# A graph layer on one core: the first product by one level of Strassen's scheme

## Chip, cores and metric

The kernel runs on one core of a Trainium2 chip. The metric is the time of one execution on the device in microseconds, as the median of several runs.

## What is computed

`x` is 50000 x 512 in fp32, `src` and `dst` are 25000 edges sorted by `dst`, `W1` and `W2` are 512 x 512.

```python
agg = jax.ops.segment_sum(x[src], dst, num_segments=N_NODES)
h = x + agg
h = jax.nn.relu(h @ W1 + b1)
h = h @ W2 + b2
x = _layernorm(x + jax.nn.relu(h), axis=-1)
```

## The kernel before

**Groups.** The 50000 nodes are cut into groups of 512 (four tiles of 128 rows): 97 full ones and a last one of 3 tiles of 112 rows. `for_groups` runs `body(g)` for groups 0 and 1, then a hardware loop over 2 to 95, then two more written out. The five engines each have a program of their own; they meet at semaphores alone, so each engine works strictly in the order in which its `body` is written, and a wait holds up all that stands behind it on that engine.

**Precision.** Every fp32 operand of a product is split in two fp32r parts, `hi` (a cast, on ScalarE) and `lo` (the fp32 value less `hi`, on VectorE), and `product` (L832) issues three matmuls, hi x hi, hi x lo and lo x hi, each from 128 rows of weights loaded just ahead of it.

**One group, TensorE** (`body`, from L893). `first_product` (L865) runs for each quarter m of the 512 outputs over four k: 48 matmuls of 512 columns, with `W1` stationary and the transposed h moving. `aggregate(0)` (L845) adds the neighbours of the next group's first 256 nodes into `ps_hT`: for each window of 128 edges, 8 matmuls of 256 columns, gathered rows against a one-hot matrix. Every half group ("side") has one base window; where more edges end in it there are further ones, under an `If` on a count that each engine loads to a register (`further_windows`, L248; `value_load`). `second_product` (L880) runs for tiles 0, 1 and 2 with 12 matmuls of 512 columns each, then `aggregate(1)`, then tile 3.

**One group, the others.** ScalarE: `hidden` (L493) makes relu(first product + b1) twice, as `hid_hi` (L501) and back in PSUM (L502), from which VectorE makes `hid_lo` (L722). `seed_hT` (L474) copies the transposed x to PSUM as the start of the sum, `drain_hT` (L484, L712) splits the sum h in `hT_hi` and `hT_lo`, `seed_g2` (L505) puts b2 in PSUM, `normalise` (L511) scales four tiles of `rows`, and `store` (L520) issues the output's DMA. VectorE: `place` (L689) builds the one-hot matrix and the gathered rows' lo part, `residual` (L725) adds relu(second product) to x, `statistics` and `mean_and_variance` follow, one tile at a time. GpSimd: `norm_factors` (L407) makes the standard deviation's inverse, `gather` (L401) gathers the edges' rows. SyncE issues the loads. `rows` holds RING = 4 groups of x.

`wait_alone` (L230) puts a wait into an instruction of its own.

## Time and profile before

| what | value |
|---|---|
| median of 3 runs | 2535.51 us (2535.13 to 2535.69) |
| the profiled execution: its time | 2535.0 us |
| the profiled execution: its span | 2533.2 us |
| granted TensorE clock, mean | 0.996 |
| TensorE matmuls | 98% of the span, 11749 instructions |
| TensorE weight loads (beside the matmuls) | 81% |
| ScalarE, VectorE, GpSimd | 61%, 57%, 23% |
| DMA | 153 GB/s over the span |

The span is the profiler's time from the first to the last instruction; the execution's own time lies 1.8 us above it. A row of the trace gives the start of an instruction in us from the start of the span, then how long it took; a matmul's 0.39 us is its way through the array, and the next one starts long before it ends, so its pace is the distance of the starts. "x4" marks rows merged into one, whose time is from the first start to the last end. In brackets stands the engine's idle time before the instruction and what ended it.

### The profile page before, as it was taken

What the parts mean: (1) busy time and instruction counts of PE and PEld (TensorE: products, weight loads), DVE (VectorE), ACT (ScalarE), POOL (GpSimd) and SP (SyncE); (2) the same over time, 40 slices, a digit from 0 to 9 for tenths busy, and PEclk for the clock granted to TensorE, in tenths of its full rate; (3) what the DMA queues carried; (4) which work ended last, traced back from release to release, by engine and by line L of the source; (5) the groups of instructions that cost most, each with busy time, mean ns of one, the idle gap of its engine ahead of it and who ended that gap; (6) DMA issues with size and microseconds to landing.
All of it is one profiled execution on the core that took longest, in us unless ns stands there. A gap on an engine that the chain in (4) does not pass through costs nothing.

```text
span 2533.2 us, 51523 instructions
## 1 busy us (share of the span) xinstructions
PE 2487.1 (98%) x11749; PEld 2055.6 (81%) x11750; DVE 1436.2 (57%) x2952; ACT 1545.3 (61%) x2641; POOL 575.9 (23%) x990
## 2 busy tenths in 40 slices
PE   5999999999999999999999999999999999999998
PEld 4888888888888888888888888888888888888886
DVE  5666656556555555555555555555555555555554
ACT  3555666656666666666666666666666666666664
POOL 4332222222222212112121121211212112121121
...
DMA packets 186846, 386.87 MB, mean 153 GB/s; under 512 B 54664, under 2 KB 54664, under 8 KB 174240
## 3 DMA queue, kind: packets, MB, share of 16 engines
...
q8 instruction: 12, 0.20, 0.0%
HBM read 284.23 MB, written 102.83 MB: 153 GB/s over the span
## 4 chain that ended last, share of the span: by engine, by line
PE 97%; DMA 1%; issue 1%; DVE 1%; SPq 0%; ACT 0%; POOL 0%; DVEq 0%; POOLq 0%; ACTq 0%
PE ps_g L830 87%; PE ps_hT L830 10%; DMA side_more_gath<-in_x,side_more_rec 0%; DMA side_more_rec<-by_dst 0%; DMA following<-in_edges 0%; DVE side_more_lo L702 0%; PE ps_g L807 0%; SPq L337 0%; SPq L332 0%; ACT side_more_hi L472 0%; ACT rows L517 0%; DVE hT_lo L716 0%; DVE uses_row L687 0%; ACT hT_hi L491 0%; ACT ps_hT L482 0%
## 5 line engine op out<-in xcount | busy, mean ns | idle before, releaser
L830 PE MATMUL ps_g<-hT_hi,w_hi 128*128 128x512 f32 x1568 | 620.3, 396 | 1.4 <-DVE hT_lo L716 1.4
L830 PE MATMUL ps_g<-w_hi,hid_hi 128*128 128x512 f32 x1564 | 620.7, 397 | 0.0
L830 PE MATMUL ps_g<-hT_hi,w_lo 128*128 128x512 f32 x1568 | 620.6, 396 | 0.0
L830 PE MATMUL ps_g<-hT_lo,w_hi 128*128 128x512 f32 x1568 | 619.7, 395 | 0.0
L830 PE MATMUL ps_g<-w_hi,hid_lo 128*128 128x512 f32 x1564 | 617.6, 395 | 0.0
L830 PE MATMUL ps_g<-w_lo,hid_hi 128*128 128x512 f32 x1564 | 614.8, 393 | 0.0
L501 ACT ACTIVATE hid_hi<-ps_g,b_col 128x512 fp32r<-128x512 f32 x392 | 270.0, 689 | 503.6 <-PE ps_g L830 503.6
L722 DVE TENSOR_TENSOR hid_lo<-ps_g,hid_hi 128x512 fp32r<-128x512 f32 x392 | 269.4, 688 | 505.6 <-ACT ps_g L502 505.6
L732 DVE SCALAR_TENSOR_TENSOR rows<-ps_g,rows 128x512 f32 (+1 forms) x391 | 270.4, 692 | 314.9 <-PE ps_g L830 212.0
L491 ACT CAST hT_hi<-ps_hT 128x512 fp32r<-128x512 f32 x392 | 211.2, 594 | 374.9 <-PE ps_hT L830 374.9
L423 POOL TENSOR_TENSOR inv_std<-var_eps,minus_half 128x4 f32<-128x4 f32 x98 | 102.1, 1042 | 1346.5 <-DVE var_eps L751 1346.5
L830 PEld LDWEIGHTS ps_g<-hT_hi,w_hi 128*128 128x128 f32 x1568 | 295.2, 188 | 72.7 <-DVE hT_lo L716 1.6
L830 PEld LDWEIGHTS ps_g<-hT_hi,w_lo 128*128 128x128 f32 x1568 | 295.2, 188 | 71.4
L830 PEld LDWEIGHTS ps_g<-hT_lo,w_hi 128*128 128x128 f32 x1568 | 295.2, 188 | 71.2
L830 PEld LDWEIGHTS ps_g<-w_hi,hid_lo 128*128 128x128 f32 x1564 | 293.5, 188 | 73.2
L830 PEld LDWEIGHTS ps_g<-w_lo,hid_hi 128*128 128x128 f32 x1564 | 294.1, 188 | 62.8
L830 PEld LDWEIGHTS ps_g<-w_hi,hid_hi 128*128 128x128 f32 x1564 | 293.9, 188 | 60.3
L716 DVE TENSOR_TENSOR hT_lo<-ps_hT,hT_hi 128x512 fp32r<-128x512 f32 x392 | 251.9, 684 | 127.4 <-ACT hT_hi L491 127.4
L517 ACT ACTIVATE rows<-rows,shift,inv_std (+1 forms) x391 | 296.5, 806 | 10.0 <-POOL shift L429 10.0
L405 POOL DMA_INDIRECT side_base_gath<-in_x,side_base_rec x196 | 214.4, 1094 | 360.5 <-issue 313.4
L739 DVE BATCH_NORM_STATS2 stats<-rows 128x6 f32 (+1 forms) x391 | 270.3, 691 | 42.9 <-DVE rows L732 4.3
L502 ACT ACTIVATE ps_g<-ps_g,b_col 128x512 f32<-128x512 f32 x392 | 255.8, 652 | 0.0
...
## 6 DMA issues: line engine op xcount, KB each, us to landing
xT_in<-in_xT SPq DMA_DIRECT2D x98, 1024.0 KB, 5.5
rows<-in_x SPq DMA_DIRECT2D x97, 1024.0 KB, 6.8
out<-rows ACTq DMA_DIRECT2D x97, 1024.0 KB, 4.3
...
rows<-in_W SPq DMA_DIRECT2D x2, 1024.0 KB, 8.1
side_more_rec<-by_dst SPq DMA_DIRECT2D x91, 1.0 KB, 2.7
side_more_gath<-in_x,side_more_rec POOLq DMA_INDIRECT x91, 5.5
```

The source lines that it names most:

```text
L405: nc.gpsimd.indirect_dma_start(out=w.gath[:, :], out_offset=None, in_=x, in_offset=bass.IndirectOffsetOnAxis(ap=w.rec[:, 0:1], axis=0), bo ...
L423: link(1, nc.gpsimd.tensor_tensor(y, v, minus_half[0:r, 0:n], ALU.pow))
L491: nc.scalar.copy(hT_hi[:, 2 * i:2 * i + 2, s * UNIT:(s + 1) * UNIT], ps_hT[i][:, :]).then_inc(hT_hi_ready, 1)
L501: nc.scalar.activation(hid_hi[:, m, 0:c], b[:, 0:c], ACT.Relu, bias=b1_col[:, m:m + 1])
L502: nc.scalar.activation(b[:, 0:c], b[:, 0:c], ACT.Relu, bias=b1_col[:, m:m + 1]).then_inc(hid_hi_ready, 1)
L517: nc.scalar.activation(y, y, ACT.Identity, bias=shift[0:r, j:j + 1], scale=inv_std[0:r, j:j + 1]).then_inc(normed, 1)
L716: nc.vector.tensor_tensor(hT_lo[:, at[0], at[1]], ps_hT[i][:, :].rearrange("p (k n) -> p k n", k=2), hT_hi[:, at[0], at[1]].bitcast(F32), ...
L722: nc.vector.tensor_tensor(hid_lo[:, m, 0:c], ps_g1[BANK_OF[m]][:, 0:c], hid_hi[:, m, 0:c].bitcast(F32), ALU.subtract).then_inc(hid_lo_read ...
L732: nc.vector.scalar_tensor_tensor(y, ps_g2[BANK_OF[t]][0:r, :], 0.0, y, ALU.max, ALU.add).then_inc(g2_read, 1)
L739: nc.vector.bn_stats(stats[0:r, t, :], rows[0:r, slot(g, t), :]).then_inc(res_step, 1)
L830: return nc.tensor.matmul(out_, a, b, start=start, stop=stop, skip_group_check=True)
```

## The change

The product of `W1` and h is taken by one level of Strassen's scheme (Winograd's form): both are cut in quarters (256 x 256 of `W1`; 256 inputs x 256 nodes of h), and four blocks of the result, C11, C12, C21 and C22, are sums of seven products M1 to M7 of a quarter or a sum of quarters of each. The sums of `W1` are made once at the start, on GpSimd. Those of h (T1 = B12 - B11, T2 = B22 - T1, T3, T4) are made in each group, T1 and T2 on VectorE from PSUM, T3 and T4 on GpSimd from SBUF; each of the seven operands is then split in hi and lo. One product is `strassen`: 12 matmuls of 256 columns. The seven take the place of `first_product`'s 48 matmuls of 512 columns. Some of the sums over products are left to PSUM's accumulation (M1 + M2 in bank X; M1, M6, M7 and M4 in bank Y), with copies from bank to bank on ScalarE (`seed_y`, `seed_z`), and others are added by VectorE (`keep_m5`, `sum_c12`, `sum_c22`). The second product's tile 3 is put off: it runs in two halves within the next group's first product. `rows` holds 2 groups in place of 4, `xT_in` one load per side, and the last group's first product has 512 columns instead of 336.

TensorE:

```diff
+            def strassen(g, m_no, bank, fresh):
+
+                j = A_OF[m_no]
+                for m in range(2):
+                    for k in range(2):
+                        at = slice(m * P, (m + 1) * P)
+                        b = slice(k * UNIT, (k + 1) * UNIT)
+                        last = product(ps_c[bank][:, m * UNIT:(m + 1) * UNIT], w1_hi[:, j, k, at], w1_lo[:, j, k, at],
+                                       op_hi[:, j, b], op_lo[:, j, b], fresh and m == 0 and k == 0, k == 1)
+                last.then_inc(m_done, 1)
...
             def body(g, shape, then, after, first_group=False):
                 if then:
                     n = further_windows(pe, g + 1)
-                for m in range(K):
-                    first_product(g, shape, m)
+                free(g, C11)
+                pe.wait_ge(op_lo_ready, 5 * g + LO11)
+                strassen(g, M1, X, True)
+                free(g, C22)
+                pe.wait_ge(op_lo_ready, 5 * g + LO_T1)
+                strassen(g, M5, W, True)
+                pe.wait_ge(op_lo_ready, 5 * g + LO21)
+                pe.wait_ge(y_seeded, 2 * (g + 1))
+                strassen(g, M2, X, False)
+                pe.wait_ge(op_lo_ready, 5 * g + LO_T2)
+                strassen(g, M6, Y, False)
+                if not first_group:
+                    second_product(g - 1, FULL, 3, (0, 1))
+                pe.wait_ge(z_seeded, g + 1)
+                strassen(g, M3, Z, False)
+                pe.wait_ge(t3_lo_ready, g + 1)
+                strassen(g, M7, Y, False)
+                if not first_group:
+                    second_product(g - 1, FULL, 3, (2, 3))
+                pe.wait_ge(c22_ready, g + 1)
+                pe.wait_ge(t4_lo_ready, g + 1)
+                strassen(g, M4, Y, False)
                 if then:
                     aggregate(0, g + 1, n)
-                second_product(g, shape, 0)
-                second_product(g, shape, 1)
-                second_product(g, shape, 2)
+                second_product(g, shape, 0, range(K))
+                second_product(g, shape, 1, range(K))
                 if then:
                     aggregate(1, g + 1, n)
-                second_product(g, shape, 3)
+                second_product(g, shape, 2, range(K))
```

`second_product(g, shape, t, part)` is as before but runs over the k in `part` and seeds and waits tile by tile; there are two banks `ps_g2` in place of three.

ScalarE:

```diff
+            def drain_first(g):
+                act.wait_ge(sides[0].base.agg_done, g + 2)
+                for i, b, r in ((0, B11, r11), (1, B21, r21)):
+                    nc.scalar.copy(op_hi[:, b], ps_hT[i][:, :]).then_inc(op_hi_ready, 1)
+                    nc.scalar.copy(r, ps_hT[i][:, :]).then_inc(raw_ready, 1)
+            def drain_second(g):
+                act.wait_ge(sides[1].base.agg_done, g + 2)
+                nc.scalar.copy(op_hi[:, B22], ps_hT[1][:, :]).then_inc(op_hi_ready, 1)
+                act.wait_ge(diff_ready, 2 * g + 1)
+                nc.scalar.copy(op_hi[:, T1], t1).then_inc(op_hi_ready, 1)
+                act.wait_ge(diff_ready, 2 * g + 2)
+                nc.scalar.copy(op_hi[:, T2], t2).then_inc(op_hi_ready, 1)
+            def drain_third(g):
+                act.wait_ge(t3_ready, g + 1)
+                nc.scalar.copy(op_hi[:, T3], r11).then_inc(op_hi_ready, 1)
+                act.wait_ge(t4_ready, g + 1)
+                nc.scalar.copy(op_hi[:, T4], r21).then_inc(op_hi_ready, 1)
+            def seed_y(g):
+                act.wait_ge(m_done, PRODUCTS * g + M1)
+                if not isinstance(g, int) or g:
+                    act.wait_ge(hid_lo_ready, BLOCKS * (g - 1) + C21)
+                for m in range(2):
+                    at = slice(m * UNIT, (m + 1) * UNIT)
+                    nc.scalar.activation(ps_c[Y][:, at], ps_c[X][:, at], ACT.Identity,
+                                         bias=b1_col[:, 2 + m:3 + m]).then_inc(y_seeded, 1)
+            def seed_z(g):
+                act.wait_ge(m_done, PRODUCTS * g + M6)
+                if not isinstance(g, int) or g:
+                    act.wait_ge(hid_lo_ready, BLOCKS * (g - 1) + C12)
+                nc.scalar.copy(ps_c[Z][:, :], ps_c[Y][:, :]).then_inc(z_seeded, 1)
...
             def body(g, shape, then, after, first_group=False):
                 if then:
                     n = further_windows(act, g + 1)
-                hidden(g, shape, 0)
-                if not first_group:
-                    seed_g2(g, 2)
-                if then:
-                    first_windows(0, g + 1, n)
-                hidden(g, shape, 1)
+                seed_y(g)
                 if not first_group:
                     seed_g2(g, 0)
                 if then:
+                    first_windows(0, g + 1, n)
+                drain_third(g)
+                hidden(g, C11)
+                seed_z(g)
+                if then:
                     first_windows(1, g + 1, n)
-                hidden(g, shape, 2)
-                hidden(g, shape, 3)
+                hidden(g, C12)
+                hidden(g, C22)
+                hidden(g, C21)
+                if not first_group:
+                    seed_g2(g, 1)
                 if then:
                     rest_further(act, 0, g + 1, n, split_hi)
-                    drain_hT(0, g + 1)
+                    drain_first(g + 1)
                     seed_hT(1, g + 1)
+                seed_g2(g, 2)
                 if not first_group:
                     normalise(g - 1, FULL, (0, 1))
                 if shape[1] == TILES:
                     seed_g2(g, 3)
+                if then:
+                    rest_further(act, 1, g + 1, n, split_hi)
+                    drain_second(g + 1)
+                if after:
+                    seed_hT(0, g + 2)
                 if not first_group:
                     normalise(g - 1, FULL, (2, 3))
-                if then:
-                    rest_further(act, 1, g + 1, n, split_hi)
-                    drain_hT(1, g + 1)
-                if not first_group:
                     store(g - 1, FULL)
-                if then:
-                    seed_g2(g + 1, 1)
-                if after:
-                    seed_hT(0, g + 2)
-
```

`hidden(g, C11)` waits for M2 and runs four activations of 256 columns; C12, C22 and C21 are one activation of 512 columns each, after `sum_c12`, `sum_c22` and M4.

VectorE:

```diff
+            def drain_second(g):
+                dve.wait_ge(raw_ready, 2 * g + 2)
+                dve.wait_ge(sides[1].base.agg_done, g + 2)
+                nc.vector.tensor_tensor(t1, ps_hT[0][:, :], r11, ALU.subtract).then_inc(diff_ready, 1)
+                dve.wait_ge(op_hi_ready, 7 * g + HI22)
+                wait_alone(dve, diff_ready, 2 * g + 1)
+                nc.vector.tensor_tensor(t2, ps_hT[1][:, :], t1, ALU.subtract).then_inc(diff_ready, 1)
+                nc.vector.tensor_tensor(op_lo[:, B22], ps_hT[1][:, :], op_hi[:, B22].bitcast(F32),
+                                        ALU.subtract).then_inc(op_lo_ready, 1)
+                wait_alone(dve, diff_ready, 2 * g + 2)
+                for b, t, hi in ((T1, t1, HI_T1), (T2, t2, HI_T2)):
+                    dve.wait_ge(op_hi_ready, 7 * g + hi)
+                    nc.vector.tensor_tensor(op_lo[:, b], t, op_hi[:, b].bitcast(F32),
+                                            ALU.subtract).then_inc(op_lo_ready, 1)
+            def keep_m5(g):
+                dve.wait_ge(m_done, PRODUCTS * g + M5)
+                nc.vector.tensor_copy(t1, ps_c[W][:, :]).then_inc(m5_ready, 1)
+            def sum_c12(g):
+                dve.wait_ge(m_done, PRODUCTS * g + M3)
+                wait_alone(dve, m5_ready, g + 1)
+                for m in range(2):
+                    at = slice(m * UNIT, (m + 1) * UNIT)
+                    nc.vector.scalar_tensor_tensor(ps_c[Z][:, at], ps_c[Z][:, at], b1_step[:, m:m + 1], t1[:, at],
+                                                   ALU.add, ALU.add).then_inc(c12_ready, 1)
+            def sum_c22(g):
+                dve.wait_ge(m_done, PRODUCTS * g + M7)
+                nc.vector.tensor_tensor(ps_c[W][:, :], ps_c[Y][:, :], t1, ALU.add).then_inc(c22_ready, 1)
...
             def body(g, shape, then, after, first_group=False):
                 if then:
                     n = further_windows(dve, g + 1)
-                hidden(g, shape, 0)
+                if not first_group:
+                    residual(g - 1, FULL, 2)
+                    statistics(g - 1, FULL, 2)
                 if then:
                     first_windows(0, g + 1, n)
-                hidden(g, shape, 1)
+                keep_m5(g)
+                hidden(g, C11)
                 if then:
                     first_windows(1, g + 1, n)
-                hidden(g, shape, 2)
-                hidden(g, shape, 3)
+                sum_c12(g)
+                sum_c22(g)
+                if not first_group:
+                    residual(g - 1, FULL, 3)
+                hidden(g, C12)
+                hidden(g, C22)
+                hidden(g, C21)
+                if not first_group:
+                    statistics(g - 1, FULL, 3)
+                    for t in range(TILES):
+                        mean_and_variance(g - 1, FULL, t)
                 if then:
                     rest_further(dve, 0, g + 1, n, place(0, g + 1))
-                    drain_hT(0, g + 1)
-                residual(g, shape, 0)
-                statistics(g, shape, 0)
-                residual(g, shape, 1)
-                statistics(g, shape, 1)
-                mean_and_variance(g, shape, 0)
-                mean_and_variance(g, shape, 1)
-                residual(g, shape, 2)
+                    drain_first(g + 1)
+                for t in range(2):
+                    residual(g, shape, t)
+                    statistics(g, shape, t)
                 if then:
                     rest_further(dve, 1, g + 1, n, place(1, g + 1))
-                    drain_hT(1, g + 1)
-                statistics(g, shape, 2)
-                mean_and_variance(g, shape, 2)
-                residual(g, shape, 3)
-                statistics(g, shape, 3)
-                mean_and_variance(g, shape, 3)
+                    drain_second(g + 1)
```

GpSimd and SyncE:

```diff
-RING = 4
+RING = 2
...
+            def last_sums(g):
+                wait_alone(pool, diff_ready, 2 * g + 2)
+                pool.wait_ge(raw_ready, 2 * g + 2)
+                nc.gpsimd.tensor_tensor(r11, t2, r11, ALU.subtract).then_inc(t3_ready, 1)
+                nc.gpsimd.tensor_tensor(r21, t2, r21, ALU.subtract).then_inc(t4_ready, 1)
+                wait_alone(pool, op_hi_ready, 7 * g + HI_T3)
+                nc.gpsimd.tensor_tensor(op_lo[:, T3], r11, op_hi[:, T3].bitcast(F32),
+                                        ALU.subtract).then_inc(t3_lo_ready, 1)
+                wait_alone(pool, op_hi_ready, 7 * g + HI_T4)
+                nc.gpsimd.tensor_tensor(op_lo[:, T4], r21, op_hi[:, T4].bitcast(F32),
+                                        ALU.subtract).then_inc(t4_lo_ready, 1)
+            def round_(g, factors=True):
+                if factors:
+                    norm_factors(g - 2, FULL)
+                gather_rest(g)
+                gather_first(g + 1)
+                last_sums(g)
...
+            def load_group(g):
+                load_xT(0, g)
+                n = load_windows(g)
+                load_xT(1, g)
+                load_x(g - 1, FULL)
+                load_rest(g, n)
```

**How the order moves.** ScalarE before, in the loop, from the end of `body(g)` over the loop's edge to the first activation of the next (`ps_hT` holds the sum of h, `TENSOR_LOAD` loads a register, L225 closes the loop):

```order
L482 COPY ps_hT<-xT_in 128x512
L482 ISA
L482 COPY ps_hT<-xT_in 128x512
L225 REGISTER_ALU
L225 COMPARE_AND_BRANCH
L250 TENSOR_LOAD n_further
L250 ISA x2
L250 TENSOR_LOAD n_further
L250 ISA x2
L501 ACTIVATE hid_hi<-ps_g_0,b_col 128x512
```

Behind the last copy stand the loop's edge and two register loads, and then `hidden` waits for the first product; the output's DMA stands some rows ahead of this piece. The same place in the change (`rows` is scaled by L634, L590 is `seed_y`):

```order
L634 ACTIVATE rows<-rows,shift,inv_std 128x512
L641 REGISTER_ALU
L642 ISA
L642 DMA out<-rows 128x4x512
L262 REGISTER_ALU
L262 COMPARE_AND_BRANCH
L287 TENSOR_LOAD n_further
L287 ISA x2
L287 TENSOR_LOAD n_further
L287 ISA x2
L590 ACTIVATE ps_c<-ps_c,b_col 128x256 x2
```

The output's DMA and the last two scalings have moved behind the copies into `ps_hT`, and the first instruction behind the edge is now `seed_y`, for which the product M2 waits on TensorE.

VectorE before, in the loop, behind the sum of side 1 (`drain_hT`, then tile 2's statistics and tile 3's residual):

```order
L716 TENSOR_TENSOR hT_lo<-ps_hT,hT_hi 128x2x256
L714 REGISTER_ALU
L716 TENSOR_TENSOR hT_lo<-ps_hT,hT_hi 128x2x256
L739 BN_STATS stats<-rows 128x6
L747 BN_AGGR mean_var<-stats 128x2
L732 ISA
L732 SCALAR_TENSOR_TENSOR rows<-ps_g_0,rows 128x512
L739 BN_STATS stats<-rows 128x6
```

VectorE in the change, behind the sum of side 1 (`drain_second`: T1, T2, then the lo parts of B22, T1 and T2):

```order
L852 TENSOR_TENSOR raw<-ps_hT,raw 128x512
L853 REGISTER_ALU
L855 TENSOR_TENSOR raw<-ps_hT,raw 128x512
L856 TENSOR_TENSOR op_lo<-ps_hT,op_hi 128x512
L860 REGISTER_ALU
L861 TENSOR_TENSOR op_lo<-raw,op_hi 128x512
L860 REGISTER_ALU
L861 TENSOR_TENSOR op_lo<-raw,op_hi 128x512
```

In place of two instructions there are five, the second needs the first one's result, and ScalarE's casts of T1 and T2 stand between them. They follow the residual and the statistics of tile 1, and tile 2's residual comes behind them, in the next `body`.

## Rows read from the trace of the kernel before

**Rows 1.** The profile's page: busy time of each engine.

```profile
PE 2487.1 (98%) x11749; PEld 2055.6 (81%) x11750; DVE 1436.2 (57%) x2952; ACT 1545.3 (61%) x2641; POOL 575.9 (23%) x990
```

**Rows 2.** The chain of work that ended last: start, us, what.

```profile
273.94 14.06 PE ps_g L830 x60
300.19 14.06 PE ps_g L830 x60
...
921.45 14.03 PE ps_g L830 x60
...
2478.35 14.03 PE ps_g L830 x60
2502.68 18.51 PE ps_g L830 x96
```

**Rows 3.** Timeline of TensorE in one group: start us, us, engine, line, instruction.

```profile
999.63 0.39 PE L830 MATMUL ps_g<-hT_hi,w_lo 128*128 128x512 f32 x1
...
1008.06 0.40 PE L830 MATMUL ps_g<-hT_hi,w_lo 128*128 128x512 f32 x1
1008.29 0.63 PE L830 MATMUL ps_hT<-side_base_onehot,side_base_hi 128*128 128x256 f32 x4
...
1009.24 0.39 PE L830 MATMUL ps_g<-w_hi,hid_hi 128*128 128x512 f32 x1
...
1014.84 0.40 PE L830 MATMUL ps_g<-w_hi,hid_hi 128*128 128x512 f32 x1
```

**Rows 4.** Timeline of VectorE in the same group.

```profile
1010.38 1.28 DVE L716 TENSOR_TENSOR hT_lo<-ps_hT,hT_hi 128x512 fp32r<-128x512 f32 x2
...
1015.26 0.69 DVE L732 SCALAR_TENSOR_TENSOR rows<-ps_g,rows 128x512 f32 x1 [1.22 <-PE ps_g L830]
1016.10 0.69 DVE L739 BATCH_NORM_STATS2 stats<-rows 128x6 f32 x1
1016.71 0.41 DVE L747 BATCH_NORM_AGGREGATE mean_var<-stats 128x2 f32<-128x6 f32 x2
```

**Rows 5.** Timeline of ScalarE in the same group, and its DMA issue in the last.

```profile
1011.26 1.13 ACT L482 COPY ps_hT<-xT_in 128x512 f32 x2 [0.53 <-DVE hT_lo L716]
1012.33 1.52 ACT L517 ACTIVATE rows<-rows,shift,inv_std  x2
1013.75 0.57 ACT L509 COPY ps_g<-b_all 128x512 f32<-128x512 f32 x1
...
2516.69 0.40 ACTq L525 DMA_DIRECT2D out<-rows  x1
```

**Rows 6.** Timeline of VectorE, behind register loads: at the start, and in an early group.

```profile
25.76 0.16 DVE L695 TENSOR_TENSOR side_base_local<-side_base_rec,const 128x1 f32<-128x1 int32 x1 [0.54 <-issue]
...
309.27 0.16 DVE L695 TENSOR_TENSOR side_more_local<-side_more_rec,const 128x1 f32<-128x1 int32 x1 [0.40 <-issue]
```

**Rows 7.** Groups by line and form: `hidden`'s second activation at 512 and 336 columns.

```profile
L502 ACT ACTIVATE ps_g<-ps_g,b_col 128x512 f32<-128x512 f32 x388 | 253.7, 654 | 0.0
...
L502 ACT ACTIVATE ps_g<-ps_g,b_col 128x336 f32<-128x336 f32 x4 | 2.0, 506 | 0.0
```

**Rows 8.** Timeline of GpSimd and of VectorE: a memset, and L428 beside L702 and alone.

```profile
0.94 0.53 POOL L378 MEMSET side_base_gath<- 128x512 f32 x1
...
1002.41 0.68 DVE L702 TENSOR_TENSOR side_base_lo<-side_base_gath,side_base_hi 128x512 fp32r<-128x512 f32 x1
...
1002.47 0.68 POOL L428 TENSOR_TENSOR newton<-mean_var,inv_std 128x4 f32<-128x4 f32 x1 [0.18 <-POOL inv_std L427]
...
2510.48 0.20 POOL L428 TENSOR_TENSOR newton<-mean_var,inv_std 128x4 f32<-128x4 f32 x1 [0.18 <-POOL inv_std L427]
```

**Rows 9.** The page's DMA issues: KB each, median us from issue to landing.

```profile
rows<-in_x SPq DMA_DIRECT2D x97, 1024.0 KB, 6.8
out<-rows ACTq DMA_DIRECT2D x97, 1024.0 KB, 4.3
```

**Rows 10.** Timeline of TensorE at the start, behind an idle time.

```profile
60.72 0.84 PE L830 MATMUL ps_hT<-side_more_onehot,side_more_hi 128*128 128x256 f32 x4 [2.15 <-DVE side_more_lo L702]
```

391 lines of the change are left out of this document (231 added, 160 removed).

## The prediction

> **What bounds the kernel now.** The page's busy shares come first: TensorE is busy for 98% of the span [rows 1], ScalarE and VectorE for 61% and 57%. Then the chain of waits, which shows the period of a group: a piece of the same kind starts every 26.25 us in the early groups (300.19 - 273.94) and every 24.33 us later ((2478.35 - 921.45) / 64) [rows 2]. Then TensorE's own timeline: the first product's 512-column matmuls start every 0.2342 us (8.43 / 36), the second's every 0.2333 us (5.60 / 24), the 256-column ones of an aggregation every 0.119 us (0.95 / 8) [rows 3]. 48 x 0.2342 + 48 x 0.2333 + 16 x 0.119 = 24.34 us: the group is TensorE's work alone, and nothing waits. From 921.45 on there are 65 full groups, none with a further window. The 32 ahead of it have about two each, 0.95 us apiece: 24 x 25.9 us from 300.19 to 921.45.
>
> So every saved matmul counts in full, as long as TensorE still never waits.
>
> **What is removed and added on TensorE.** 48 matmuls of 512 columns (11.24 us) go, 7 x 12 = 84 of 256 columns come: 84 x 0.119 = 10.00 us. The aggregation's row is the right price, since it too loads new weights for each matmul of 256 columns. That gives back 1.24 us a group. The second product's amount does not change; half of tile 3 stands now behind M6, half behind M7, as cover for other engines. If nothing waited, the span would fall by 97 x 1.24 = 120 us.
>
> **What is added on the path: a new ring of waits.** Before, ScalarE and VectorE had whole groups of slack. Now M2 waits for `seed_y`, which stands on ScalarE behind the whole end of the preceding `body`. I follow the path from the end of tile 1 of the second product (call it 0) to the start of M2, in groups without further windows:
>
> - VectorE's residual starts at 0.42 (1014.84 to 1015.26), its statistics 0.84 later, the next instruction 0.61 after that [rows 3, 4]: T1 starts at 1.87. The aggregation that it also needs ends at 0.95.
> - T2 needs T1's result: 0.84 later, like statistics behind residual. It ends 0.69 later, and ScalarE starts 0.20 behind VectorE's end (1010.38 + 0.68 to 1011.26) [rows 4, 5]: 3.60.
> - ScalarE: the cast of T2 and two copies into `ps_hT`, 3 x 0.535 (1011.26 to 1012.33 for two) [rows 5]: 5.21. Two scalings, 1.52: 6.73. The output's DMA issue, which waits for them, 0.40: 7.13 [rows 5].
> - The loop's edge with two register loads. In the trace they are always covered. The nearest row is VectorE's at the start, 0.54 us of idle "issue" with two loads [rows 6]; the other row has 0.40 idle beyond the 0.61 of the instruction ahead, about 1.0, with one load and a branch. The bounds are 0 (hidden) and 1.0; I take 0.54: 7.67.
> - `seed_y`, two of 256 columns. 512 columns take 0.654 and 336 take 0.506 [rows 7], so 256 take 0.44; two in a row overlap by 0.09, as the scalings do: 0.79. TensorE starts about 0.10 later, an estimate, since VectorE to ScalarE above has 0.20 and no row has the way to TensorE: 8.56.
>
> TensorE has in this time the aggregation (0.95), tile 2 (2.80), M1 and M5 (2.86): 6.61 us. So it stands still for 8.56 - 6.61 = **1.95 us** ahead of M2, and the group comes to 24.33 - 1.24 + 1.95 = 25.04: **0.71 us more** than before. The sign turns where the path is 7.85 us.
>
> With a further window on side 1, T1 waits for the longer aggregation (end at 1.91, T1 at about 2.16): the wait is 1.95 + 0.29 - 0.95 = 1.29. But a second one comes: between M2 and M3 TensorE has 2.86 + 1.40 = 4.26 us, and ScalarE has b2's copy, two more casts of gathered rows, those of T3 and T4, four activations of 256 columns and `seed_z`: 0.51 + 4 x 0.535 + 4 x 0.35 + 0.57 = 4.6, some 0.4 over. Net about +0.45 for these 32.
>
> **The other waits, at nothing.** M5 needs T1's lo part: T2 is done at 3.4, then come the lo parts of B22 and T1, 2 x 0.6: 4.6, and M5 is due at 5.2. Without that cover it costs what it is late, and only beyond M2's stall. Tile 0's third quarter needs C21's lo part 2.35 us after M4's end; VectorE starts four instructions in a row 0.42 after M4's start, and the last ends about 1.6 after M4's end. The four sums on GpSimd: nothing in the trace does such work; a memset of the size, which only writes, takes 0.53 [rows 8], three accesses at that rate 1.6; I take 1.1. T3 and T4 are then done at 5.9 (at most 6.9), and ScalarE asks for them at 9.5, behind `seed_y`, b2's copy and a cast; their lo parts have 4 us until M7. RING = 2: x is loaded when the store two groups back has landed, 4.3 + 6.8 = 11.1 us [rows 9] from a store 3.4 us behind M1's start, and is wanted 18.5 behind it: 4 us of cover.
>
> By the Trainium skill, "GPSIMD Engine Reference", "3.1 Elementwise — side-by-side cycle accounting", GpSimd needs about 2.6 cycles of 1.2 GHz per element for two inputs; that is 1.1 us for 512, an estimate from that page, and the sum would be the same.
>
> GpSimd and VectorE hinder each other: L428 takes 0.68 us when it starts beside VectorE's L702, which ends just as it does, and 0.20 alone [rows 8]. T3 and T4 on GpSimd fall on VectorE's lo parts of T1 and T2. Held up by both until 5.9, T1's lo part is done at 6.6 and M5 starts 1.5 late, at 6.7, and ends at 8.1: still ahead of M2 at 8.56. So nothing is added at 1.1 us each, but the cover is then used up.
> The Trainium skill, "SBUF — State Buffer", "Who interferes with whom", says that an instruction of VectorE with two SBUF inputs and one of GpSimd that reads SBUF exclude each other for the whole instruction. By that rule the hold-up is real; the row agrees.
>
> **Start and end.** The last group's first product was 18.51 - 12 x 0.2333 - 36 x 0.2333 = 7.31 us [rows 2] at 336 columns; now 10.0, plus a stall of 1.4 without register loads: +4. Seven weight splits for four, W2 loaded later, against no wait ahead of M1: +1 (-2 to +5), hidden mostly by the first group's gathers.
>
> **Sum.** 65 x 0.71 + 32 x 0.45 + 4 + 1 = 46 + 14 + 5 = +65 us on a span of 2533.2: 2598. The execution's time is 1.8 above its span, 2535.0, and 0.5 below the median: **2600 us**, 2.5% slower.
>
> **Rivals.**
>
> - *A, the path is short enough.* The DMA issue and the register loads (0.94 us together) run while the scalings still work on ScalarE. The path is then 7.62, below the 7.85 at which the sign turns: -0.23 in 65 groups, about -0.49 in 32, -15 - 16 + 5 = -26: **2509 us**. For it: the loads are never seen on ScalarE in the trace. Against: the DMA waits for the last scaling's end. If ScalarE's whole path were covered, TensorE alone would set 2535 - 120 + 4 = 2419. Chance 0.22, with all times that are faster.
> - *B, half hidden.* About 0.7 us of the path goes and the two effects cancel: 2530 to 2541, within the 0.2% (5 us) that a measurement of this kernel can tell from no change. Chance 0.07.
> - *C, the port.* GpSimd's sums take 2.0 us each, or others of its instructions come in between. T1's lo part is then held until 7.7, M5 ends at 9.9, 1.3 us behind M2's seed, and each group costs 1.3 more: **2726 us**. It decides from 1.3 us a sum on. For it: L428's row. Chance 0.07.
> - *D, the clock or the pace.* 2 us of idle before M2 may lower TensorE's granted clock: behind an idle of 2.15 us four matmuls of 256 columns took 0.84 in place of 0.63 [rows 3, 10], in a stretch with little work, and it was 0.996 on average in the whole. Or the 256-column matmuls do not keep their 0.119 us: a weight load takes 0.175 us on average (2055.6 / 11750) [rows 1], and 84 at that pace would give 14.7 us, +4.7 a group, 3060 us. Against: the aggregations load weights just so. Chance 0.02 for both.
> - *The forecast's own case*, a stall ahead of M2 of 1.5 to 2.7 us in most groups, has 0.62: 2541 to 2680.
>
> **The range.** With the loads at 1.0 in place of 0.54: +0.46 x 97 = 45, 2645; further branches on the path, each a few tenths, 2680. Below, it reaches into A: 2515. Left out are the rest of A, C and D: 2515 to 2680. Faster 0.22, same 0.07, slower 0.71.
>
> **What would show it.** Right: TensorE idle some 2 us a group, always ahead of M2, released by ScalarE's `seed_y` (L590); a period near 25.0 in the late groups; 256-column matmuls at 0.119; ScalarE's row of `seed_y` about 1 us behind the end of the last scaling. Wrong: a period below 24.3; a wait for M5 on VectorE's lo part, or for M7 on GpSimd, that ends later than M2's seed; idle VectorE ahead of the residual for x. The whole is wrong if the gap ahead of M2 is under 1.24 us and no other gap stands in the group.

## The result, and the profile after

The changed kernel takes **2993.72 us** (median of 4 runs, 2989.64 to 2995.45) where the kernel before takes 2535.32: a ratio of 1.181, 95% interval 1.179 to 1.182. The prediction was 2600 us, with a range of 2515 to 2680. It is slower, and for a stall at the place that was named, but by seven times the amount.

The page of the kernel after (engine, busy us, share, instructions; then tenths of full clock in 40 slices) and its list of waits (engine, line, releaser: us in total, times, longest):

```profile
PE 2541.7 (85%) x15279; PEld 2312.5 (77%) x15280; DVE 1963.0 (66%) x3645; ACT 1792.6 (60%) x3333; POOL 1048.6 (35%) x1386
...
PEclk9899999999989999999999999999999999999999
...
PE ps_c L1004 <- ACT ps_c L590: 356.6, 95, 4.4
ACT ps_c L590 <- issue: 300.5, 95, 3.7
```

TensorE does 11.24 - 10.00 us less in a group, and yet it is busy for 2541.7 us against 2487.1 [rows 1]. It also waits 356.6 us for `seed_y` (L590), once in nearly every group, and `seed_y` itself waited for nothing that is on another engine ("issue").

ScalarE's timeline in one late group (start us, us, engine, line). Tile 1 of the second product ends at 1520.27, which is the prediction's point 0:

```profile
1523.70 0.62 ACT L575 CAST op_hi<-raw 128x512 fp32r<-128x512 f32 x1 [0.22 <-DVE raw L855]
1524.22 1.11 ACT L559 COPY ps_hT<-xT_in 128x512 f32<-128x512 f32 x2
1525.27 1.52 ACT L634 ACTIVATE rows<-rows,shift,inv_std  x2
1527.03 0.39 ACTq L642 DMA_DIRECT2D out<-rows  x1
1529.81 0.81 ACT L590 ACTIVATE ps_c<-ps_c,b_col 128x256 f32<-128x256 f32 x2 [3.03 <-issue]
```

The chain of waits over the end of that stretch (L262 is the loop's branch, L287 a register load):

```profile
1527.45 0.04 ACTq L262
...
1527.86 0.29 ACTq L287
...
1528.50 0.88 ACTq L287
...
1529.41 0.15 ACTq L287
```

The DMA issue ends 7.15 us behind point 0; the prediction had 7.13. `seed_y` starts at 9.54, and the prediction had 7.67. The loop's edge with its two register loads takes 2.39 us, not 0.54.

TensorE's timeline around M2, one group earlier:

```profile
1501.22 0.58 PE L1004 MATMUL ps_c<-op_hi,w_hi 128*128 128x256 f32 x1 [3.77 <-ACT ps_c L590]
...
1501.81 0.41 PE L1004 MATMUL ps_c<-op_hi,w_lo 128*128 128x256 f32 x1
...
1506.50 0.63 PE L1004 MATMUL ps_g<-w_hi,hid_hi 128*128 128x512 f32 x1
1506.93 0.61 PE L1004 MATMUL ps_g<-w_lo,hid_hi 128*128 128x512 f32 x1
...
1507.61 0.39 PE L1004 MATMUL ps_g<-w_hi,hid_hi 128*128 128x512 f32 x1
1507.84 0.39 PE L1004 MATMUL ps_g<-w_lo,hid_hi 128*128 128x512 f32 x1
```

TensorE stands still for 3.77 us. Behind that, matmuls of 256 columns start every 0.213 us and those of 512 every 0.43, about twice the 0.115 and 0.23 of full clock: 1.2 GHz in place of 2.4, for 6 us. 24 x (0.213 - 0.115) + 2 x 0.2 = 2.8 us are lost there. Behind the next idle the first five matmuls still run at full clock, and then the half clock comes, for a shorter time:

```profile
1530.67 0.39 PE L1004 MATMUL ps_c<-op_hi,w_hi 128*128 128x256 f32 x1 [3.79 <-ACT ps_c L590]
1530.90 0.28 PE L1004 MATMUL ps_c<-op_lo,w_hi 128*128 128x256 f32 x1
1531.02 0.28 PE L1004 MATMUL ps_c<-op_hi,w_lo 128*128 128x256 f32 x1
...
1531.64 0.41 PE L1004 MATMUL ps_c<-op_hi,w_hi 128*128 128x256 f32 x1
1531.85 0.41 PE L1004 MATMUL ps_c<-op_lo,w_hi 128*128 128x256 f32 x1
```

All 61 late groups have such a stretch, and most of the early ones (28 of 33). The granted clock is 0.917 over the whole, 0.996 before.

**Where the 454.7 us between the two spans are.** "Late" groups are those without further windows, "early" ones the 32 ahead of them. From one output DMA to the next, the mean period of the late groups (61 of them) is 28.58 us, against 24.32 before; the 32 early ones take 30.72 against 25.97. That is 268 us (63 groups) and 152 us; the first store is another 30 later. These 30 are not the preparations: M1 of group 0 starts at 84.2 us, where the first product started at 84.8. The first two groups take 42.3 and 36.8 us in place of 30.9 and 30.1, and the store stands later in its group.

### The profile page after: what moved, and what is told of

It reads as the page before. It is cut to its first block, busy times and chain, and to the rows that moved or that the text cites. A ratio compares the mean times of both kernels' runs of the same rounds, so it can differ in the third digit from the quotient of the medians.

```text
span 2987.9 us, 64726 instructions
## 1 busy us (share of the span) xinstructions
PE 2541.7 (85%) x15279; PEld 2312.5 (77%) x15280; DVE 1963.0 (66%) x3645; ACT 1792.6 (60%) x3333; POOL 1048.6 (35%) x1386
## 4 chain that ended last, share of the span: by engine, by line
PE 61%; issue 10%; DVE 9%; ACT 9%; ACTq 9%; DVEq 1%; DMA 1%; SPq 0%; POOL 0%; POOLq 0%
PE ps_c L1004 27%; PE ps_g L1004 26%; PE ps_hT L1004 7%; ACTq L287 5%; ACT rows L634 5%; DVE raw L855 2%; ACT ps_hT L559 2%; DVE raw L852 2%; DVE rows L896 2%; ACT ps_c L590 2%; ACTq L642 1%; DVE side_more_lo L832 1%; DVEq L278 1%; ACTq L262 0%; DMA side_more_gath<-in_x,side_more_rec 0%
## 5 line engine op out<-in xcount | busy, mean ns | idle before, releaser
L1004 PE MATMUL ps_c<-op_hi,w_hi 128*128 128x256 f32 x2744 | 860.7, 314 | 390.7 <-ACT ps_c L590 356.6
L1004 PEld LDWEIGHTS ps_c<-op_hi,w_hi 128*128 128x128 f32 x2744 | 597.5, 218 | 429.9 <-ACT ps_c L590 371.7
L1004 PE MATMUL ps_c<-op_lo,w_hi 128*128 128x256 f32 x2744 | 843.8, 308 | 0.0
L1004 PE MATMUL ps_c<-op_hi,w_lo 128*128 128x256 f32 x2744 | 841.3, 307 | 0.0
L1004 PEld LDWEIGHTS ps_c<-op_lo,w_hi 128*128 128x128 f32 x2744 | 600.6, 219 | 11.4
L1004 PEld LDWEIGHTS ps_c<-op_hi,w_lo 128*128 128x128 f32 x2744 | 600.7, 219 | 0.0
L619 ACT ACTIVATE hid_hi<-ps_c 128x512 fp32r<-128x512 f32 x294 | 166.2, 596 | 471.4 <-PE ps_g L1004 381.9
L866 DVE SCALAR_TENSOR_TENSOR hid_lo<-ps_c,hid_hi 128x512 fp32r<-128x512 f32 x392 | 252.7, 683 | 160.7 <-ACT ps_c L608 151.1
L634 ACT ACTIVATE rows<-rows,shift,inv_std (+1 forms) x391 | 297.2, 808 | 72.0 <-POOL shift L474 71.9
L832 DVE TENSOR_TENSOR side_base_lo<-side_base_gath,side_base_hi 128x512 fp32r<-128x512 f32 x196 | 135.4, 691 | 248.2 <-ACT side_base_hi L547 248.2
L590 ACT ACTIVATE ps_c<-ps_c,b_col 128x256 f32<-128x256 f32 x196 | 79.5, 444 | 302.1 <-issue 300.5
L626 ACT COPY ps_g<-b_all 128x512 f32<-128x512 f32 x391 | 230.2, 589 | 46.2 <-DVE rows L896 35.0
```

The source lines that it names most:

```text
L590: nc.scalar.activation(ps_c[Y][:, at], ps_c[X][:, at], ACT.Identity, bias=b1_col[:, 2 + m:3 + m]).then_inc(y_seeded, 1)
L619: nc.scalar.activation(hid_part(hid_hi, block_), bank_of(block_), ACT.Relu).then_inc(hid_hi_ready, 1)
L626: nc.scalar.copy(ps_g2[t % 2][:, :], b2_all[:, :]).then_inc(g2_seeded, 1)
L634: nc.scalar.activation(y, y, ACT.Identity, bias=shift[0:r, j:j + 1], scale=inv_std[0:r, j:j + 1]).then_inc(normed, 1)
L832: nc.vector.tensor_tensor(w.lo[:, :], w.gath[:, :], w.hi[:, :].bitcast(F32), ALU.subtract).then_inc(w.lo_ready, 1)
L866: nc.vector.scalar_tensor_tensor(hid_part(hid_lo, block_), bank_of(block_), 0.0, hid_part(hid_hi, block_).bitcast(F32), ALU.max, ALU.subtr ...
```

## The experiments

In the table, "late" and "early" are these mean periods, "idle" is TensorE's idle time in a late group with the product ahead of which it stands, and clock the mean granted clock over the whole run. The expectations name theories by letters. S: register loads cost their time wherever they stand on ScalarE. R: they cost nothing at the loop's edge. G: TensorE's clock falls behind a long idle. N: it falls behind any idle of 1 us. P: it falls because of the 256-column products.

| kernel | time | ratio to before (95%) | late | early | idle | clock |
|---|---|---|---|---|---|---|
| before | 2535.3 | 1 | 24.32 | 25.97 | none | 0.996 |
| after | 2993.7 | 1.181 | 28.58 | 30.72 | 3.8 M2 | 0.917 |
| e1_loads | 2789.9 | 1.099-1.102 | 26.17 | 29.19 | 1.95 M2, 0.6-1.1 M3 in half | 0.959 |
| e5_more_loads | 3170.8 | 1.249-1.253 | 30.69 | 32.16 | 5.5 M2 | 0.890 |
| e4_fill | 2850.3 | 1.123-1.127 | 26.63 | 29.90 | 1.08 M2 | 0.990 |
| e2_store | 2613.4 | 1.030-1.034 | 23.88 | 28.01 | 0.65 M2 | 0.984 |
| e12_wait | 2816.4 | 1.108-1.112 | 26.68 | 28.99 | 2.56 M2 | 0.948 |
| e3_both | 2856.8 | 1.124-1.131 | 26.91 | 29.79 | 0.65 M2, 1.85 M3 | 0.938 |
| e6_norms | 2781.8 | 1.095-1.099 | 25.72 | 29.80 | 1.8 M3, 0.3 M4 | 0.940 |
| e9_tile3 | 2847.0 | 1.119-1.125 | 26.20 | 30.73 | 1.0-1.3 M2, 1.0 M3, 0.8 M4 | 0.972 |
| e8_free | 2625.3 | 1.032-1.036 | 23.46 | 29.41 | 0.4 M4 | 0.959 |
| e10_sums | 2575.9 | 1.014-1.018 | 23.88 | 27.54 | 0.65 M2 | 0.986 |
| e11_all | 2588.0 | 1.019-1.023 | 24.00 | 27.55 | 0.65 M2, 0.2 M3 | 0.987 |
| e14_pool | 2786.1 | 1.098-1.101 | 25.11 | 31.31 | 0.65 M2, 1.35 M3 | 0.969 |
| e13_best | 2722.8 | 1.073-1.076 | 23.98 | 31.39 | 0.4 M2, 0.25 M4 | 0.965 |
| e16_order | 2570.5 | 1.013-1.016 | 24.13 | 26.77 | 0.55 M3 | 0.991 |
| e15_dsum | 2556.9 | 1.007-1.010 | 24.12 | 26.37 | 0.55 M3, 0.26 M4 | 0.991 |
| e17_back | 2451.3 | 0.966-0.968 | 23.02 | 25.16 | none | 0.991 |

### The register loads and the idle time

**e1_loads**

```diff
             def body(g, ...):
-                if then:
-                    n = further_windows(act, g + 1)
                 seed_y(g)
                 if not first_group:
                     seed_g2(g, 0)
                 if then:
+                    n = further_windows(act, g + 1)
                     first_windows(0, g + 1, n)
```

> ScalarE's two register loads are moved from the loop's edge, ahead of seed_y, to behind seed_y and b2's copy. Theory S (sequencer: in the trace of after the loop's edge takes 2.39 us between the end of the DMA issue and seed_y, where 0.54 was taken, and most of it is the register loads): seed_y comes about 1.9 us earlier, M2 at about 8.5 us behind tile 1's end, the stall falls from 3.8 to about 1.9 us, the period from 29.4 to at most 27.5 us: time at most 2810. If the half clock follows the length of the idle (theory G), it may also stay away, and then the period is 25.0 and the time 2600. Rival R (the time goes to the loop's branch and to the DMA issue, the loads only fill a wait): under 0.3 us a group, 2965 to 2994. Rival P (the half clock is the answer to the 256-column products, whatever the idle): 2810, with 2.8 us a group still lost at the half clock.

**e5_more_loads**: `further_windows(act, g + 1)` once more ahead of the first.

> Two further register loads (the same two values read once more) stand at ScalarE's loop edge, ahead of seed_y. Theory S: the path grows by what two loads take, 1 to 2 us: period 29.4 + 1 to 2 us, time 3090 to 3190. Rival R (the loads are hidden under branch and issue): no change, 2994 to 3010.

**e4_fill**: the line of M5 is written three times, the first two without `m_done`.

> M5's twelve matmuls are issued three times (the first two sets are overwritten, the result is the same), so that TensorE works for 2.8 us more in the time in which it stood still for 3.8 us. ScalarE's path is left as it is, M2 starts at the same 10.4 us behind tile 1's end. Theory G (the idle ahead of M2 lets the granted clock fall to half, which costs about 2.8 us a group): the idle is now 1.0 us, the clock stays at 2.4 GHz, the granted clock is above 0.98, the period is 29.4 - 2.8 = 26.6 us and the time about 2720, though TensorE has 24 more matmuls a group. Rival P (256-column products with a new weight each are what lowers the clock): no gain, 2994 or more, granted clock 0.92 or lower. Rival N (the clock falls at any idle of 1 us): 2994.

e1 gave 2789.9: the edge without loads takes 0.54 us, from the end of the DMA issue (1524.84) to `seed_y` (1525.38), so the two loads took 2.39 - 0.54 = 1.85 there. e5 gave (3170.8 - 2993.7) / 97 = 1.83 us more a group, of which 5.5 - 3.8 = 1.7 us are idle time ahead of M2 in the late groups. So the loads' price where they are exposed is 1.7 to 1.85 us for two, and R falls.

TensorE's row ahead of M2 in e1, and in e4:

```profile
1499.78 0.39 PE L1003 MATMUL ps_c<-op_hi,w_hi 128*128 128x256 f32 x1 [1.96 <-ACT ps_c L590]
```

```profile
1507.68 0.38 PE L1004 MATMUL ps_c<-op_hi,w_hi 128*128 128x256 f32 x1 [1.08 <-ACT ps_c L590]
```

e1's idle is 1.95 to 1.96 us, the predicted stall, but the late period is 26.17 and not 25.04: in 31 of 61 late groups matmuls behind these 1.95 us run at the half clock, and the other 30 have 0.6 to 1.1 us of idle ahead of M3 in its place. e4 has 24 more matmuls of 256 columns in a group, and its late period is 26.63, as theory G had it, with full clock in all 61. So it is not the 256-column products that let the clock fall: P falls, and N with it. e4 changed two things, a shorter idle and more work; e2_store below shortens the idle to 0.65 us without more work, and has full clock in all 61 late groups too, so it is the idle. e4's time missed (2850 for 2720), since the early groups gained little (29.90); G's number had taken all 97 alike.

### What puts the loads on the path

**e2_store**

```diff
                 seed_y(g)
                 if not first_group:
                     seed_g2(g, 0)
+                if not first_group and (not isinstance(g, int) or g >= 2):
+                    store(g - 2, FULL)
...
                     normalise(g - 1, FULL, (2, 3))
-                    store(g - 1, FULL)
```

> The output's DMA issue alone is moved from the loop's edge to behind seed_y and b2's first copy (it is then the store of the group before last); the register loads stay ahead of seed_y. Theory S: the path loses the issue's 0.39 us and the 0.24 ahead of it: the stall falls from 3.8 to about 3.15 us and the time by 97 x 0.65 = 63 us, to 2930, more if the half clock comes less often. Rival R (the issue runs beside the register loads or the branch): no change, 2980 to 2995.

It gave 2613.4, a gain of 380 us where 63 was expected. Moving 0.39 us of DMA issue took 3.1 us off the path. ScalarE's timeline shows no gap behind the scalings, and the chain shows why: the loads (L287) begin before the scalings start and are over before they end. The first fence is the timeline, the second the chain.

```profile
1547.79 1.52 ACT L634 ACTIVATE rows<-rows,shift,inv_std  x2
1549.21 0.78 ACT L590 ACTIVATE ps_c<-ps_c,b_col 128x256 f32<-128x256 f32 x2
```

```profile
1547.46 0.28 ACTq L287
...
1548.09 0.28 ACTq L287
...
1548.39 0.16 ACTq L287
```

Theory S, in which loads cost their time wherever they stand, falls. The new theory was that the wait for the last scaling, ahead of the DMA issue, had stopped ScalarE's queue. **e12_wait** puts that wait back alone:

```diff
                     normalise(g - 1, FULL, (2, 3))
+                    act.wait_ge(normed, (g - 1) * TILES + TILES)
```

> e2_store, in which the output's DMA issue stands behind seed_y, had a stall of 0.65 us ahead of M2 in place of 3.8: not 0.65 less, as theory S had it, but 3.1 less, and in its trace the two register loads run while the scalings still do. New theory W: ScalarE's queue reads ahead while the engine works, so that register loads and branches cost nothing there; the wait for the last scaling, which stood ahead of the DMA issue, stopped it, and only then did loads (1.85 us) and branch come onto the path. Here e2_store has that wait alone put back at the old place (no DMA issue behind it, the same semaphore and value). Theory W: the stall ahead of M2 is 0.65 + 1.85 + what the branch and the wait take, 2.5 to 3.3 us, half clock in many groups: late period 26 to 28.5 us, time 2800 to 2950. Rival D (it was the DMA issue that stopped the queue): as e2_store, 2613.

It gave 2816.4, inside what the new theory had (2800 to 2950), 203 us more than e2_store, with 2.56 us of idle ahead of M2, and `seed_y` behind 1.79 us of "issue":

```profile
1499.21 1.52 ACT L634 ACTIVATE rows<-rows,shift,inv_std  x2
1502.51 0.81 ACT L590 ACTIVATE ps_c<-ps_c,b_col 128x256 f32<-128x256 f32 x2 [1.79 <-issue]
```

That is shown, then: a wait alone, with no DMA behind it, turns hidden register loads into exposed ones. What the kernel after has beyond it, 3.8 - 2.56 = 1.2 us, is the DMA issue itself (0.39, and 0.24 ahead of it), and loads that take longer behind it: in the chain the two take 1.1 us here, as in e2_store, and 1.7 in the kernel after (1527.86 to 1529.56). The Trainium skill, "Perfetto Trace Analysis", "Sequencer Loop", says that the sequencer pushes instructions for its engine into a queue, where they wait for their semaphores, and executes control instructions itself; e2_store and e12_wait agree with it, 0.65 and 2.56 us.

**e3_both** is e1_loads and e2_store together.

> Register loads and DMA issue both stand behind seed_y. e1_loads had a stall of 1.95 us ahead of M2, still with some 4 us at the half clock in every second group. Theory S: 0.65 less, a stall of 1.3 us. Theory G (the clock falls behind an idle of about 2 us or more, not behind 1.1 us as in e4_fill): granted clock above 0.99, period of the late groups 23.1 + 1.3 plus what M3 waits for seed_z, at most 1.5: 24.4 to 25.9 us, time 2590 to 2700. Rival N (the loads and the store now delay seed_z by as much as they gave): 2790, as e1_loads.

2856.8, the rival's side and worse: late period 26.91. The loads were free at the loop's edge by now. Behind `seed_y` they stand behind nothing long, and hold up the cast, T3, T4 and `seed_z`: 1.8 to 1.9 us ahead of M3 in the late groups, 3.4 in the early ones, and half clock in 49 of 61 late groups.

**e6_norms** moves loads, scalings of tiles 2 and 3, and store behind `seed_y`, and C11's activations behind `seed_z`:

```diff
                 seed_y(g)
+                    normalise(g - 2, FULL, (2, 3))
+                    store(g - 2, FULL)
+                if then:
+                    n = further_windows(act, g + 1)
...
                 drain_third(g)
-                hidden(g, C11)
                 seed_z(g)
+                hidden(g, C11)
```

> All that can leave ScalarE's path ahead of seed_y leaves it: the register loads, the scalings of tiles 2 and 3 and the store (both of the group before last) now stand behind seed_y; seed_z stands ahead of C11's activations and b2's first copy behind them. The path from tile 1's end is then residual, statistics, T1, T2, cast of T2, two copies (5.2 us), the loop's branch (under 0.5) and seed_y with the way to TensorE (0.9): 6.6 us, as much as TensorE has to do. Theory S with G: stall under 0.3 us, granted clock above 0.98, period 23.1 to 23.6 us, time 2425 to 2480, faster than the kernel before. Rivals: a wait at M3 for seed_z, or at tile 0 for x, takes its place, 0.5 to 1.5 us a group: 2500 to 2570; P (the 256-column products lower the clock by themselves): above 2700.

No stall is left ahead of M2, but 1.8 us ahead of M3: the store stands again behind the scalings that it waits for, and ScalarE then shows 2.69 us of "issue" ahead of the cast. The rival had the place right and its price too low (2782 for 2570): the half clock was not in it (33 of 61 late groups), nor the 3.1 us ahead of M3 in the early groups.

### The other half of the change

**e9_tile3** takes the halves of tile 3 out of the first product and puts tile 3 behind tile 2:

```diff
                 second_product(g, shape, 2, range(K))
+                second_product(g, shape, 3, range(K))
```

> Undoes the second half of the change alone: tile 3 of the second product stands directly behind tile 2 again, not in halves behind M6 and M7 of the next group; the seven products stay. TensorE has then 2.80 us more to do ahead of M2: that stall falls from 3.8 to about 1.0 us. Ahead of M3 and M4 the cover of 1.4 us each is gone: M3 waits for C11's four activations and seed_z, about 0.9 us, M4 for VectorE's sum, about 0.8. Theory G (only long idles lower the clock): full clock, period 23.1 + 2.7 = 25.8 us, time about 2690, faster than the change as made. Rival (the halves of tile 3 are worth more than they cost): 2990 or more; rival P (the 256-column products lower the clock): above 2900.

The three idles are as expected (1.0 to 1.3, 1.0 and 0.8 us), the late period is 26.20 for 25.8, and no late group has a half clock, though the three add up to more than e3's idles. The time missed, 2847.0 for 2690, in the early groups (30.73), where the idles are longer, 2.4 us ahead of M4 on average, and the half clock comes in 18 of 33. With tile 3 put off, the change as made takes 147 us more: its cover was taken from M2, where the stall was.

### The early groups, GpSimd and VectorE

**e8_free** is e6_norms with loads and further casts moved into ScalarE's idle time ahead of C12, and on VectorE the further windows ahead of `sum_c12`.

> As e6_norms (no stall ahead of M2 in the late groups, but 1.8 us ahead of M3, since the register loads now held up the cast, T3, T4 and seed_z), with the register loads and the further windows' casts moved on into the time in which ScalarE waits for C12. Theory S: no chain on ScalarE is longer than TensorE's work beside it; both stalls are gone, the late period is 23.1 to 23.5 us, the granted clock above 0.99, and the time 2420 to 2500: faster than the kernel before. Rival: a wait for VectorE's sums ahead of M7 or M4 of 0.3 to 1 us remains, 2500 to 2560; rival P (the 256-column products themselves lower the clock): above 2600.

Late period 23.46, inside the expectation; the time is not (2625.3), since the early groups wait 3.0 us ahead of M4: VectorE's sum for C22 now stood behind all further windows. **e10_sums** turns that round, on e2_store: ScalarE's further casts ahead of C12, VectorE's further windows behind `sum_c22`.

> e2_store with the further windows moved: ScalarE casts them ahead of C12 and not between seed_y and seed_z, and VectorE takes them up behind the two sums for C12 and C22 and not ahead of them. e2_store loses its time in the 32 early groups only (28.0 us each against 26.0 before, by stalls of 0.9 to 1.0 us ahead of M3 for seed_z and of 2.0 us ahead of M4 for VectorE's sum); the late ones stand at 23.88. Theory: those two stalls are the further windows' work in the two queues, and go: early groups 25.2 to 26 us, late ones unchanged at 23.9: 2613 - 32 x 2 to 2.8 = 2525 to 2550. Rival: the windows' work is then late for the aggregation ahead of tile 0, the stall moves there: 2590 to 2615.

2575.9, outside both ranges: the early groups fell by 0.5 us only. One shows why, in VectorE's row and GpSimd's:

```profile
509.60 5.87 DVE L839 TENSOR_SCALAR side_base_onehot<-const,side_base_local 128x256 fp32r<-128x256 f32 x1
```

```profile
510.31 1.30 POOL L498 TENSOR_TENSOR raw<-raw 128x512 f32<-128x512 f32 x1
511.56 1.31 POOL L499 TENSOR_TENSOR raw<-raw 128x512 f32<-128x512 f32 x1
512.83 1.27 POOL L501 TENSOR_TENSOR op_lo<-raw,op_hi 128x512 fp32r<-128x512 f32 x1
514.05 1.25 POOL L504 TENSOR_TENSOR op_lo<-raw,op_hi 128x512 fp32r<-128x512 f32 x1
```

A comparison that takes 0.35 us in most groups (median of L839) lasts here, and in 14 more of the early groups, until GpSimd's fourth sum is done. And T3 (L498) starts only behind the gathers of the further windows, so that `seed_z` is late too. **e11_all** has the statistics of tile 1 behind `drain_second`:

> e10_sums, and VectorE's statistics of tile 1 stand behind drain_second, so that T1 and T2 come 0.75 us earlier. Theory: the last 0.65 us ahead of M2 go: late period 23.1 to 23.25 us, the time 2455 to 2500, faster than the kernel before by 1.5 to 3%. Rival (ScalarE's own queue, seeds and B22's cast, sets the time of T2's cast, or VectorE's later statistics delay tile 2's residual and b2's copy): late period 23.5 to 23.9, 2500 to 2550.

2588.0. Its rival had the mechanism, not the price (2500 to 2550): ScalarE stood still for GpSimd's shift (L474, 1.0 us), and T2's cast came no earlier. **e14_pool** puts GpSimd's sums ahead of the further gathers, and **e13_best** adds e11's move, the scalings of tiles 0 and 1 behind `seed_y`, `seed_z` ahead of C11, and VectorE's C11 behind its sums.

> e10_sums with GpSimd's four sums of T3 and T4 ahead of the gathers of further windows, not behind them, and the register loads behind both. In e10_sums' early groups T3 and T4 come 1.3 us late for ScalarE (which holds up seed_z: 2.2 us of idle ahead of M3), and a one-hot comparison of VectorE that takes 0.35 us alone takes 5.87 us beside the four sums. Theory Q (both come from the gathers standing ahead of the sums): the stall ahead of M3 falls to under 0.7 us, the early groups from 27.5 to about 25.8 us, the late ones stay at 23.9: time 2510 to 2530. Rival (the gathers then come too late for the aggregation, or VectorE is held as long wherever the sums stand): early groups 27 us or more, 2560 or more.

> e14_pool, with VectorE's statistics of tile 1 behind drain_second; ScalarE's scalings of tiles 0 and 1 behind seed_y, so that it no longer waits 0.97 us for GpSimd's shift ahead of B22's cast; seed_z ahead of C11's activations, and C11's lo part on VectorE behind the two sums. In e11_all the earlier T1 gave nothing, since ScalarE's queue stood at that wait. Theory: the last 0.65 us ahead of M2 go, the late period is TensorE's own 23.1 to 23.3 us, early groups 25 to 25.8: 2450 to 2495, 1.5 to 3% faster than the kernel before. Rival: seed_z or VectorE's sums come 0.3 to 0.8 us late behind the moved scalings: 2490 to 2540, no gain on e14_pool.

Both were wrong in their main line, and both clauses of e14's rival held; e13's 2722.8 is above its rival's 2540 too. The further gathers came too late for the aggregation (3.4 us of idle there in e14, early period 31.3). No comparison of the early groups is held up any more in e14, but the sums met VectorE again, now at the lo parts of T1 and T2, which take 1.28 us for two when alone. In e14_pool:

```profile
1520.43 3.80 DVE L870 TENSOR_TENSOR op_lo<-raw,op_hi 128x512 fp32r<-128x512 f32 x2
```

```profile
1521.14 1.30 POOL L499 TENSOR_TENSOR raw<-raw 128x512 f32<-128x512 f32 x1
1522.39 1.28 POOL L500 TENSOR_TENSOR raw<-raw 128x512 f32<-128x512 f32 x1
```

In the kernel after the same was there, smaller: L825, one column, 0.15 us alone, takes 2.09 us at 519.52 while L498 and L499 run. The Trainium skill, "SBUF — State Buffer", "Who interferes with whom", says that an instruction of VectorE with two SBUF inputs contends with one of GpSimd that reads SBUF, for ports that are locked and not shared; the rows of L870 and L825 agree (3.80 us for 1.28, 2.09 for 0.15), and show more: VectorE got nothing between two sums of GpSimd that follow each other directly.

**e16_order** is e13_best with the sums behind all gathers again and `seed_g2(g - 1, 3)` behind `seed_y`; **e15_dsum** also gives T3 and T4 to VectorE:

```diff
+                nc.vector.tensor_tensor(r11, t2, r11, ALU.subtract).then_inc(t3_ready, 1)
+                nc.vector.tensor_tensor(r21, t2, r21, ALU.subtract).then_inc(t4_ready, 1)
```

> e13_best with GpSimd's sums behind all gathers again, as in e10_sums, and with b2's copy for tile 3, which kept B22's cast waiting for tile 1's residual, behind seed_y. In e13_best and e14_pool the sums ran 1 us earlier, beside VectorE's lo parts of T1 and T2, and two of these took 3.8 to 4.1 us in place of 1.28. Port theory (an instruction of VectorE with its operands in SBUF stands still until GpSimd's run of sums is over, wherever the two meet): the lo parts of T1 and T2 take 1.28 us again in the late groups, the late period falls from 23.98 to 23.1 to 23.4 us; the early groups stay above 27 us, since there the sums meet VectorE's one-hot comparisons. Time 2520 to 2560. Rival (GpSimd is not the cause): the late period stays at 24.0.

> e16_order with T3 and T4 summed by VectorE, behind the lo part of T2 (two more instructions of 0.64 us on it a group); GpSimd keeps their two lo parts alone. Port theory: VectorE is held for 2.5 us at most in place of 5, and T3 and T4 no longer wait for GpSimd's gathers: the stall of 2.2 us ahead of M3 in the early groups goes. Late period 23.1 to 23.4, early groups 25 to 26.5 us: 2470 to 2525, faster than both kernels. Rival (VectorE, with 1.3 us more, is now late with tile 2's residual or the sum for C22): late period 23.8 or more, 2530 to 2570.

The lo parts are back at 1.28 us, here in e16_order:

```profile
1519.13 1.28 DVE L873 TENSOR_TENSOR op_lo<-raw,op_hi 128x512 fp32r<-128x512 f32 x2
```

The early groups fell from 31.4 to 26.8 and 26.4. But both late periods missed, 24.1 for 23.1 to 23.4, and both times with them (2570.5 and 2556.9): 24.0 is the number of e16's rival, that GpSimd is not the cause, yet the row above shows that the lo parts had been held up by it. The late groups now had another wait: `seed_z`, 0.55 us ahead of M3, behind the scalings that had been moved there. **e17_back** puts these two back, where ScalarE had become idle:

```diff
                 seed_g2(g, 2)
+                if not first_group:
+                    normalise(g - 1, FULL, (0, 1))
```

> e15_dsum with ScalarE's scalings of tiles 0 and 1 back at their old place, ahead of B22's cast, where ScalarE now stands idle for 2.1 us in the late groups and 2.6 in the early ones. e15_dsum has 0.55 us of idle left ahead of M3 (for seed_z, behind these scalings) and 0.26 ahead of M4 (VectorE's sums, behind the cast of the second gathered row, behind them too). Theory: both go, B22's cast comes at most 0.35 us later: late period 23.1 to 23.6 us in place of 24.12, early groups 25.6 to 26.2 in place of 26.5: 2480 to 2530, faster than the kernel before by 0.2 to 2%. Rival (ScalarE's queue is then late for T2, as in e11_all, and the stall moves back ahead of M2): late period 23.7 to 24.2, 2530 to 2560.

**2451.25 us**, 3.3% faster than the kernel before (ratio 0.966 to 0.968), and 29 us below the range expected: the late groups take 23.02 for 23.1 to 23.6, the early ones 25.16 for 25.6 to 26.2. Its page, and what TensorE still waits for in the whole run ahead of the first product's matmuls:

```profile
PE 2365.3 (97%) x15279; PEld 2119.8 (87%) x15280; DVE 2009.7 (82%) x3841; ACT 1779.5 (73%) x3333; POOL 859.1 (35%) x1190
...
L1019 PE MATMUL ps_c<-op_hi,w_hi 128*128 128x256 f32 x2744 | 780.7, 285 | 13.4 <-ACT ps_c L594 3.8
```

With the same 15279 matmuls the late period is 23.02 us: TensorE's work alone, and the prediction's 24.33 - 1.24 = 23.09.

## Why the prediction was wrong

- **What bounds the kernel, and what TensorE saves: right.** e17_back shows the 1.24 us; the 256-column matmuls keep 0.115 to 0.119 us at full clock.
- **The path up to the DMA issue: right.** T1 at 1.87 (1.87), T2's cast at 3.43 (3.60), the scalings' end at 6.52 (6.73), the issue's end at 7.15 (7.13).
- **"The loop's edge with two register loads ... I take 0.54", with bounds 0 and 1.0: the step that failed.** It was 2.39 us: 1.85 for the loads (e1; e5 has 1.7 to 1.83) and 0.54 for branch and wait. The bounds came from two rows of VectorE [rows 6], in which idle "issue" was read as the whole price; how far VectorE's queue had read ahead under its preceding instruction was not asked. Stall 3.8 in place of 1.95: +1.85 us a late group. `seed_y` starts 3.0 us behind the end of the last scaling, where the prediction asked for about 1.
- **The half clock, rival D: put at nothing in the sum, and wrongly.** Its time, 3060, is near the result, but was worked out for another pace of the 256-column matmuls, which is not what happened. The 2.15 us row [rows 10] was the right evidence, 0.84 for 0.63. It costs 28.58 - 23.02 - 3.78 = 1.8 us a late group on average. The predicted stall itself would have brought it: e1, with 1.95 us, is 1.1 us a group above 25.04, some of it the wait ahead of M3 (0.4 on average) and the rest the half clock.
- **The early groups: too low.** 30.72 against 26.4. The stall ahead of M2 is 3.65 us on average, not 1.29, and for the same loads: e1, without them, has 1.40. The predicted 0.4 ahead of M3 does not show in the kernel after, and is 1.9 where M2 waits less (e1). One of 1.4 us ahead of M4 in about a third of these groups, for VectorE's sum behind the further windows, was not foreseen at all, and the half clock comes here too.
- **GpSimd: price near, place wrong.** A sum takes 1.27 us, not 1.1. M5 was not held, but not for the reason given: the sums stand behind the gathers and start 6.1 us behind point 0 (L498 at 1526.36), when VectorE's lo parts of T1 and T2 are over (1525.46); T3 and T4 are done at 8.6, not 5.9. And the port was looked for at M5 only; it acts where VectorE's windows and GpSimd's sums meet.
- **Rival A** was half a truth: the loads do run under the scalings where nothing stops them (e2), but the wait ahead of the DMA issue, named as the argument against, holds up the loads too (e12).
- **Sum.** 65 x 3.54 = 230 us in the late groups, 32 x 4.4 = 140 in the early ones, and 20 at the ends, in part the first two groups: the 390 us between spans 2598 and 2987.9. The start itself, predicted at +1, came out at -0.6; that the first groups would be the slowest was not in it.
